# Attention with four row strips: each strip's q and k matmuls get 32 rows instead of 8 or 9

**Profile.** How to read it: one execution, slowest core, us unless ns; L and a number is a source line. 1 busy time by engine, 2 the same in 40 slices (tenths; PEclk the granted TensorE clock), 3 DMA queues, 4 the chain that set the end, 5 groups by cost and what they waited for, 6 DMA issues and landing times. The chain is left out here.

```text
span 2817.0 us, 25929 instructions
## 1 busy us (share of the span) xinstructions
PE 2583.6 (92%) x9906; PEld 1029.7 (37%) x9907; DVE 940.9 (33%) x2482; ACT 718.5 (26%) x907; POOL 159.2 (6%) x228
## 2 busy tenths in 40 slices
PE   6899999999999999973679999999999999998586
PEld 3334343333333233242443434333423333234364
DVE  6423243324333332220242324323433333222344
ACT  1122212232232223331213221232132232233122
POOL 2000000000000000005300000000000000000433
PEclk9555555555555555556865555555555555555698
DMA  3000000000010000001220010000000000000012
GB/s 101 24 1 23 8 8 8 8 0 8 1 39 1 1 1 1 1 3 58 72 49 1 32 32 9 1 0 1 0 1 1 1 1 1 1 1 1 30 41 78
DMA packets 35215, 45.54 MB, mean 16 GB/s; under 512 B 4560, under 2 KB 25968, under 8 KB 34784
## 3 DMA queue, kind: packets, MB, share of 16 engines
q1 hardware_dynamic: 30784, 35.08, 4.3%
q0 software_dynamic: 4320, 8.92, 0.9%
HBM read 29.56 MB, written 16.82 MB: 16 GB/s over the span
## 5 line engine op out<-in xcount | busy, mean ns | idle before, releaser
L615 PE MATMUL mx<-kt,qt 8*128 8x512 f32 (+3 forms) x2560 | 1152.7, 981 | 32.6 <-PEq L374 23.5
L650 PE MATMUL st<-qt,kt 9*128 9x512 f32 (+3 forms) x2560 | 1020.3, 970 | 4.5 <-ACT probs_at L685 4.4
L685 ACT ACTIVATE probs_at<-st 128x1024 f32<-128x1024 f32 (+3 forms) x640 | 567.4, 897 | 1314.4 <-PE st L650 713.3
L728 DVE TENSOR_REDUCE mxp_at<-mx 128x1 f32<-128x512 f32 x768 | 495.5, 687 | 878.0 <-PE mx L615 871.8
L615 PEld LDWEIGHTS mx<-kt,qt 8*128 8x128 f32 x2560 | 447.5, 309 | 364.6 <-issue 213.7
L650 PEld LDWEIGHTS st<-qt,kt 9*128 9x128 f32 x2560 | 363.0, 307 | 480.8 <-issue 431.2
L666 PE MATMUL av<-probs_at,vs 128*32 128x512 f32 (+3 forms) x2560 | 524.5, 921 | 0.0
L730 DVE CUSTOM_DVE_ANT_0 junk_at<-mx,maskN 128x384 f32<-128x384 f32 (+3 forms) x512 | 234.4, 489 | 585.7 <-PE mx L615 574.5
L934 POOL DMA_INDIRECT perm<-rows,pos x64 | 61.8, 966 | 2511.6 <-DVE pos L917 1248.9
L666 PEld LDWEIGHTS av<-probs_at,vs 128*32 128x32 f32 x2560 | 68.6, 142 | 363.3 <-issue 314.8
L655 PEld LDWEIGHTS st<-maskTb,identb 128*128 128x128 bf16 x512 | 32.7, 108 | 212.0 <-issue 211.5
(11 more groups left out here) (223 smaller groups left out, 978.0 us busy)
## 6 DMA issues: line engine op xcount, KB each, us to landing
w_sb<-in_w_dram SPq DMA_DIRECT2D x16, 256.0 KB, 2.9
perm<-in_pad_dram SPq DMA_DIRECT2D x1, 2600.0 KB, 10.6
rows_f<-perm SPq DMA_DIRECT2D x39, 65.0 KB
rows_f<-perm SPq DMA_DIRECT2D x8, 260.0 KB
q_heads<-qf_pj SPq DMA_DIRECT2D x8, 256.0 KB, 3.3
qt<-q_heads SPq DMA_DIRECT2D x32, 64.0 KB
k_heads<-qf_pj SPq DMA_DIRECT2D x8, 256.0 KB, 5.3
kt<-k_heads SPq DMA_DIRECT2D x32, 64.0 KB
```

The source lines that it names most:

```text
L615: pe.matmul(buf[:, 0:w], QT[row(j, HD), g, (4 * Q + qb) * P:(4 * Q + qb + 1) * P], KT[row(j, HD), g, c * CH:c * CH + w], start=True, stop= ...
L650: mm = pe.matmul(st[half][:, y, off:CH], KT[row(j, HD + 1), g, kb * P:(kb + 1) * P], QT[row(j, HD + 1), g, Q * CH + off:(Q + 1) * CH], sta ...
L685: act.activation(probs[:, s % PB, 2 * half:2 * half + 2, off:CH], st[half][:, :, off:CH], ACT.Exp, scale=SCALE).then_inc(exp_done[half], 1)
L728: ins = v.tensor_reduce(dst, buf[:, 0:w], AX.X, ALU.max)
```

**Timings so far.**

| | before |
|---|---|
| median of 2 runs | 2820.97 us (2817.99 to 2823.95) |
| profiled execution | 2818.89 us, span 2817.0 us |
| mean granted TensorE clock | 0.559 |
| TensorE matmul busy | 2583.6 us (92%) |
| VectorE busy | 940.9 us (33%) |
| ScalarE busy | 718.5 us (26%) |
| GpSimd busy | 159.2 us (6%) |

**Reference program.**

```python
q = (x @ W_q).reshape(b, t, N_HEADS, HEAD_DIM).transpose(0, 2, 1, 3)
...
q = apply_rope(q)
k = apply_rope(k)
scores = jnp.einsum('bhqd,bhkd->bhqk', q, k) / jnp.sqrt(jnp.float32(HEAD_DIM))
causal = jnp.tril(jnp.ones((t, t), dtype=bool))
scores = jnp.where(causal[None, None], scores, -jnp.inf)
attn = jax.nn.softmax(scores, axis=-1)
out = jnp.einsum('bhqk,bhkd->bhqd', attn, v)
```

**Patch.** q's whole tile is filled with 0 at the start (k's already was with 1). The row of the negated maxima moves from row 8 of each strip to row 31 (`ONE`). The matmuls for the maxima take 31 rows of each strip and those for the transposed scores 32. Rows 8 to 30 hold 0 in q and 1 in k, so the products are unchanged; row 31 is the maxima's, as row 8 was. The waits on the fills count one more.

```diff
@@ -35,7 +35,7 @@
 GH = 4
 NG = H // GH
 RT = P // GH
-ONE = HD
+ONE = RT - 1
 MXBUF = 3
 PB = 3
 
@@ -232,9 +232,10 @@
 
             @block.gpsimd
             def _(g):
+                g.memset(m.QT[:], 0.).then_inc(pool_set, 1)
                 g.memset(m.KT[:], 1.).then_inc(pool_set, 1)
                 g.memset(m.VS[:], 0.).then_inc(pool_set, 1)
-                g.wait_ge(pool_set, 2)
+                g.wait_ge(pool_set, 3)
                 g.memset(m.VS[:, :, :, HD:HD + 1], 1.).then_inc(pool_set, 1)
 
             @block.vector
@@ -377,7 +378,7 @@
                 if L == 1:
                     load_rows(sp, m, 0, dram, got)
                 else:
-                    sp.wait_ge(m.sem("pool_set"), 3)
+                    sp.wait_ge(m.sem("pool_set"), 4)
 
                 def store(n):
                     i, c = steps[n]
@@ -476,7 +477,7 @@
                         act.wait_ge(latT_turned, c + 1)
                         act.activation(latT[:, cols(c)], bank[1 + c][0:LAT], ACT.Identity, bias=m.lngb[:, 1:2],
                                        scale=m.lngb[:, 0:1]).then_inc(latT_ready, 1)
-                    act.wait_ge(m.sem("pool_set"), 3)
+                    act.wait_ge(m.sem("pool_set"), 4)
                     for c in range(NC4):
                         v_rows(c)
 
@@ -612,7 +613,7 @@
                         if (qb, c, j) == (0, 0, 0):
                             for z in range(Q + 1):
                                 pe.wait_ge(heads_in[z], 16 * 2 * GH * (L + 1))
-                        pe.matmul(buf[:, 0:w], QT[row(j, HD), g, (4 * Q + qb) * P:(4 * Q + qb + 1) * P], KT[row(j, HD), g, c * CH:c * CH + w],
+                        pe.matmul(buf[:, 0:w], QT[row(j, ONE), g, (4 * Q + qb) * P:(4 * Q + qb + 1) * P], KT[row(j, ONE), g, c * CH:c * CH + w],
                                   start=True, stop=True, tile_position=(RT * j, 0)).then_inc(mx_ready, 1)
                     elif kind == "turn":
                         pe.wait_ge(max_final, UB + x + 1)
@@ -647,8 +648,8 @@
                         pe.wait_ge(exp_done[half], SB + s)
                     for y in range(2):
                         j = 2 * half + y
-                        mm = pe.matmul(st[half][:, y, off:CH], KT[row(j, HD + 1), g, kb * P:(kb + 1) * P],
-                                       QT[row(j, HD + 1), g, Q * CH + off:(Q + 1) * CH], start=True, stop=True, tile_position=(RT * j, 0),
+                        mm = pe.matmul(st[half][:, y, off:CH], KT[row(j, RT), g, kb * P:(kb + 1) * P],
+                                       QT[row(j, RT), g, Q * CH + off:(Q + 1) * CH], start=True, stop=True, tile_position=(RT * j, 0),
                                        skip_group_check=on_diagonal(s))
                     if on_diagonal(s):
                         for y in range(2):
```

**Forecast.** The prediction took TensorE at the low clock to bound the two attention stages; at 2.4 GHz their 2,210 us would become 1,330, plus 607 us for the other stages, 1,937, stated as 1,940 us, range 1,690 to 2,300.

**Effect.** Run time went down by 30.6%.

| | before | after |
|---|---|---|
| median of 2 runs | 2820.97 us | 1956.38 us (1946.53 to 1966.22) |
| ratio, 95% interval | | 0.6935 [0.6782, 0.7088] |
| profiled execution, its span | 2818.89 us, 2817.0 us | 1946.53 us, 1944.7 us |
| mean granted TensorE clock | 0.559 | 0.875 |
| TensorE matmul busy | 2583.6 us | 1701.2 us |

A forecast was written before the change was run, and what follows sets the result against it.

The forecast's parts named there:

- attention is bound by TensorE and held at the low clock though busy: Two attention stages: TensorE busy 2,198 of 2,210 us at granted clock 0.51; being busy is not what holds it down.
- more rows raise the clock: Attention's two matmul groups feeding 8 or 9 rows per 32-row strip: using all 32 gets TensorE granted 2.4 GHz.
- The strongest other way: Attention: tiled matmuls stay at low clock, or zeros are not activity; at most 2,828 us; within 2% had chance 0.16.
- each matmul lasts as long as before at an equal clock: Attention's widened matmuls: no instruction or column removed, so each should keep its length at an equal clock.
- 2.4 GHz is granted through attention: Both attention stages: TensorE gets the upper clock throughout, so its 2,198 us busy would halve to about 1,100.
- VectorE and ScalarE would leave gaps: Attention: VectorE's 716 and ScalarE's 598 us stay below 1,100, but three score banks, two exponent halves and the order leave gaps.
- The estimate: Both attention stages: 60% of 2,210 us, that is 1,330 us, allowing for gaps and fixed latencies.
- The second reason: Attention: fixed latencies do not halve with the clock; no separate size, included in the 60%.
- The sum: Whole kernel: attention's 1,330 us plus 607 us kept by the other stages makes 1,937, stated as 1,940 us.
- The fill of q cost what it was said to: Start of the kernel: one added fill of q's tile, as long as the 6.92 us one of k's, beside other loads.

**Why the prediction was right, and where it missed.**

The main cause of the 31% is the clock that TensorE was granted in the attention stages. It was 0.51 of full speed before, the lower level of 1.2 GHz, with TensorE busy 1,143.68 of 1,151.40 us in layer 0; with 31 and 32 rows of each strip in use it is 0.92 and 0.90 in the two layers, and these stages went from 1,151.4 and 1,152.8 us to 708.4 and 718.3. That the clock shortens the matmuls, and not their width, was shown in one kernel, in which the scores alone got 32 rows: its 8-row matmuls lasted 625 ns in a stretch at the upper level and 1,097 in one at the lower, its 32-row matmuls 624 and 1,103.

- **That attention is bound by TensorE and held at the low clock though busy** was right. The Trainium skill, page "TensorE: Matmul & The Clock Gate", section "What's actually happening", has a hardware block set the clock by "how busy the PE has been recently". Read as the busy time of a profile, this trace does not agree: 99% busy at 0.51. By the runs here, the rows in use count too.
- **That more rows raise the clock** was right, and the rows are the cause: with only the scores wide the kernel took 2413.5 us, with only the maxima wide 2639.0, with three quarters of each strip's rows in use 2353.4, with half of them a median of 2817.96, as before the change. The kernel with half has all else that the change brings, the fill of q and the moved row. Both groups and more than 24 rows were needed for the whole gain.
- **The strongest other way**, that zeros do not count as activity or that matmuls in strips stay at the low clock whatever their rows hold, fell: in the same strips the clock rose to 0.92 and 0.90, and with zeros in the added rows of both q and k the time was 1958.27 us.
- **That each matmul lasts as long as before at an equal clock** was right: in stretches of nearly nothing but maxima, at a clock of 0.50, 31-row matmuls took 1,136 ns in the kernel after, and 8-row ones 1,136 ns in the kernel before. The weight loads agree: 411.35 us of them in layer 0 with 8 and 9 rows, 411.51 with 15 and 16 at the same granted clock. The Trainium skill, page "TensorE: Matmul & The Clock Gate", section "LDWEIGHTS (loading the stationary operand)", has the load take its time from the columns and not from the rows; this trace agrees.
- **That 2.4 GHz is granted through attention, so that TensorE's busy time halves to about 1,100 us,** is the step that missed. It is 699.0 + 708.0 = 1,407 us. One part: a mean clock of 0.92 and 0.90, with two levels at 0.5 and 1.0, leaves about 16% and 20% of the stages at the lower one, an estimate of 257 us. One such stretch, 272 to 296 us, held nearly nothing but maxima, and its clock was 0.50. The other part: a record's length does not halve with the clock; the matmuls of the values, which the change leaves alone, last 1,061 ns at the lower level and 605 at the upper, 57%. Together they give the measured time: of the 2,287 us that TensorE was busy before, 257 at the old pace and the rest at 57% make about 1,414.
- **That VectorE and ScalarE would leave gaps** missed too. The maxima waited for VectorE 9.9 us in all and the scores for ScalarE 5.4; TensorE stayed busy 99% of attention. The estimate was 60% of the old length, for gaps and for latencies that do not halve, and 62% was measured (1,426.7 of 2,304.2 us). The second reason held, as the 57% shows. That the number came close is in part luck: the gaps did not come, and the time at the low clock, for which the estimate had no term, took their place.
- **The sum.** I had taken attention as 2,210 us; by its first and last matmuls it is 2,304.2, so 94 us of it stood among the stages that keep their time. This error lowered the forecast gain by 38 us (40% of 94), about as much as 60% in place of the measured 62% raised it (44 us). The fill of q cost what it was said to, 6.92 us, and the first stage grew by 7.8: a VectorE copy that began 0.09 us after the start of the last of GpSimd's three large fills lasted 6.99 us and ended with that fill, where it had taken 0.60 before.

Not settled: how the clock depends on the number of rows between the points that were run, and what counts besides the rows. Rows are not all of it: with 31 rows and TensorE busy throughout, a stretch of nearly nothing but maxima was granted 0.50, and with only the scores wide, two stretches with the same three kinds of matmul were granted 1.00 and 0.50. The rows of the standing and of the streaming operand grew together in all kernels, so which of them counts was not tried. It stays open too why, with the maxima alone wide, one layer was granted 0.62 and the other 0.52 for the same work.

**What to carry to other kernels.**

When a stage is bound by TensorE, read its granted clock beside its busy time. Here such stages, 99% busy at 0.51, became 38% shorter (2,304.2 to 1,426.7 us), and added rows of zeros were enough: they cost no matmul time at an equal clock, and 7 us for one fill. Check it in each stage by itself and try all of the large groups together, since here each alone gave only part of it (404 us for the scores, 178.5 to 199 for the maxima, 864.6 for both).

**What the hardware showed that was not expected.**

- The clock does not follow the rows in proportion. With 8 and 9, 15 and 16, 23 and 24, and 31 and 32 rows of each strip, the first attention stage was granted 0.51, 0.51, 0.66 and 0.92.
- Rows that hold zeros on both sides count like others: 1958.27 us with zeros in q and k, 1956.38 with zeros in q and ones in k.
- A wide stretch of one kind can still drop to the low clock: with nearly nothing but 31-row maxima, TensorE was busy 24.00 of 24 us and granted 0.50.
- At a clock of 0.50 the number of rows leaves a matmul's length alone: the 512-column maxima lasted 1,136, 1,135, 1,135 and 1,136 ns with 8, 15, 23 and 31 rows.
- With half of each strip's rows in use the time spread more: 2763.98 to 2823.5 us in eight executions, where the kernel before gave 2809.71 to 2826.11 in 13.
- VectorE's small copies can last as long as a GpSimd fill beside them: 6.99 us instead of 0.60.
